# A four-layer graph network on one core: the last 14 groups of the first node pass moved from the loop of layer 1's second half into the loop of layer 2's destination terms

## The chip, the cores and the metric

The kernel runs on one core of a Trainium2 chip. The metric is the time of one execution on the device in microseconds (us); the median over the runs shown is compared. The kernel has no other core to wait for, so everything that follows is about five engines of one core: TensorE (PE), VectorE (DVE), ScalarE (ACT), GpSimd (POOL) and the DMA queue of SyncE (SP).

## The reference, cut to what matters

```python
x = layernorm(x + L0(x, src, dst))          # graph convolution + linear on [conv, x]
x = layernorm(x + L1(x, src, dst))          # graph convolution, relu
x = layernorm(x + L2(x, edges, edge_attr))  # batch norm over edges, segment mean, batch norm over nodes
x = layernorm(x + L3(x, edges, weight))     # weighted messages, linear
# L2: h = elu(bn(cat[x[src], edge_attr] @ W1 + b1)); agg = segment_mean(h, dst)
#     z = cat[x, agg] @ W2 + b2;  out = elu(bn(z))    <- the bn needs sums over all 50,000 nodes
```

There are 50,000 nodes of 128 features and 12,500 edges, so most nodes receive no edge. For such a node layers 0 and 1 need nothing but the node's own row: a product with a matrix, a layer norm, an addition and a second layer norm. The batch norm of layer 2 over the nodes needs the sum and the second moments of these rows (a Gram matrix, x^T x), corrected for the nodes that do receive edges.

## The kernel before, in words

All work goes by groups of 7 tiles of 128 rows (`G = 7`), 896 rows of 128 features, 448 KB. The nodes are `NG = 56` groups, the edges `EG = 14` groups. Each engine runs a program of its own, in the order in which it is written, and the programs meet only in semaphore waits (`wait(engine, step, count)`). Nothing is reordered at run time.

**The first node pass** (`p1_...`) handles one group of nodes in these steps, named by their semaphores:

- SP loads the transposed rows (`p1_load`), PE adds a bias and multiplies by `wM` (`p1_mm`, lines 720 and 779, into the PSUM tile `pX` or `pY`).
- `p1_first`: ACT sums the squares of each row (7 activations, L1063, with an accumulator read after each) and takes the root (L1076). DVE inverts it (L1597) and scales and shifts the rows (7 instructions, L1604), which ends step `s`.
- `p1_second`: ACT sums the squares of the result (L1063) and takes the root (L1086). DVE inverts (L1597), masks (L1612, L1617) and scales (7 instructions, L1619), which ends step `xm`.
- SP stores the rows (`p1_store`), PE adds their Gram product to `acc` (`p1_gram`, L785).

Before the change the 56 groups are spread in four lots of 14: one lot in a loop of its own (`loop_b`), one in the loop of layer 0's edges (`loop_c`), one in the loop of layer 1's first half (`loop_d`) and the last one in **the loop of layer 1's second half** (`loop_e`). That loop has 14 turns, one for each group of edges. In a turn POOL gathers 7 x 128 rows of the layer-1 sums into `GS[:, u]` (two buffers, L600 and L604), DVE adds them to the rows and normalises them (L1734, L1738, L1710, L1717, then the reciprocal L1597 of ACT's root L1198, then L1726), PE transposes the result and multiplies it (L880, L872) and ACT copies and squares the product (L1203, L1209, L1210). POOL may refill a buffer when DVE has passed L1749 of the turn that used it.

After it come a batch norm over the edges and the loop of layer 2's messages (`loop_f`), and then **the loop of layer 2's destination terms** (`loop_g`), again 14 turns. In a turn of it:

- DVE scales the group's sums, loaded by SP (L1840, step `sc`); PE makes `pX` from a stored tile and these sums (L872, then 7 products with the identity, L946, step `zd`); ACT copies `pX` and squares it (L1329, L1330).
- POOL gathers 7 x 128 rows of sums into `GS[:, u]`; DVE scales them (L1845); PE makes `pZ` from `YS` and these rows (L872, L946, step `zs`); ACT copies `pZ` (L1333).

Behind the loop DVE copies the finished Gram matrix out of `acc` (L1850), PE multiplies it (L966), and the batch norm over the nodes follows (L1756 to L1768). The next loops need its result.

Of the kernel before, what the change touches and what calls it, by code (L numbers as in the profile page):

```python
# [39 lines left out]
D = 128  # L40
G = 7
NODES, EDGES = 50000, 12500
NT = 392
NG = NT // G
# [58 lines left out]
def build(nc, x, xT, edge_attr_T, dst1, src, weight, W_conv_T, b_conv, W_aggr, b_aggr, W_l1, b_l1,  # L103
# [7 lines left out]
    with ctx:  # L111
# [87 lines left out]

        def elu_exp(u):  # L200
            return scratch((10, 11)[u])
# [164 lines left out]
        def _(sp):  # L366
# [22 lines left out]
            def p1_store(q, u):  # L389
                wait(sp, p1["xm"], p1["xm"].done(q))  # L390
                sp.dma_start(x2_dram[bass.ds(q, 1), :, :].rearrange("a p (k f) -> p (a k) f", k=G), masked(u)[:, :, 0:D]).then_inc(p1_st[u], 16)
# [65 lines left out]
            with sp.Fori(0, EG // 2) as i:  # L457
                for u in (0, 1):
# [3 lines left out]
                    agg_store(1, q, i, u, D)  # L462
            boundary(1, D)
# [4 lines left out]
            def loop_e(q, i, u, more):  # L468
                if more:
                    ea_load(q + 1, 1 - u)  # L470
                    p1_load(q + (3 * EG + 3), 1 - u)
                p1_store(q + 3 * EG, u)
# [6 lines left out]
            wait(sp, p1["gram"], p1["gram"].prev(NG))  # L479
            for u in (0, 1):  # L480
                sp.wait_ge(p1_x[u], 16 * (NG // 2 + 1))
# [232 lines left out]
        def _(pe):  # L714
# [67 lines left out]
            def p1_gram(q, u):  # L782
                wait(pe, p1["xm"], p1["xm"].done(q))
                for k in range(G):
                    last = mm(acc[:, 0, 0:D + 1], masked(u)[:, k, 0:D], masked(u)[:, k, 0:D + 1], start=False, stop=False, skip_group_check=True)  # L785
# [57 lines left out]
            def agg_and_p1(n, w):  # L843
# [4 lines left out]
                def body(q, i, u, more):  # L848
# [3 lines left out]
                    if n == 1 and more:  # L852
# [23 lines left out]
            def loop_e(q, i, u, more):  # L876
# [5 lines left out]
                if more:  # L882
                    p1_mm(q + (3 * EG + 2), i + (3 * (EG // 2) + 1), u)
# [5 lines left out]
                if more:  # L889
                    p1_gram(q + (3 * EG + 1), 1 - u)  # L890


            p1_mm(3 * EG + 1, 3 * (EG // 2), 1)
            p1_gram(3 * EG, 0)
            each_group(pe, loop_e)
            wait(pe, p1["s"], p1["s"].prev(NG + 1))
# [52 lines left out]
            def loop_g(q, i, u, more):  # L949
# [10 lines left out]
                add_rows(pZ, lambda k: GS[:, u, k, 0:D]).then_inc(s4["zs"].sem, 1)  # L960


            each_group(pe, loop_g)
# [91 lines left out]
        def _(act):  # L1055
# [10 lines left out]
            def p1_first(q, u, of=pX):  # L1066
# [5 lines left out]
                square_sums(tiles(of), scratch(2 + u), SS1, p1["sq"])  # L1072
# [5 lines left out]
            def p1_second(q, h, u):  # L1078
# [925 lines left out]
```

## Time and profile before

| what | value |
|---|---|
| median of 3 runs | 1801.18 us (1800.66 to 1808.26) |
| the profiled execution's own time | 1803.62 us |
| its span | 1801.6 us |
| busy: PE, DVE, ACT, POOL | 66%, 67%, 59%, 56% of the span |
| loop of layer 1's second half, from the first to the last copy L1203 | 672.4 to 857.5 us |
| loop of layer 2's destination terms, from the first to the last scaling L1845 | 1087.9 to 1215.3 us |

The last two rows are from the two lines' instructions in the trace, which give the first and the last start of each. Such a stretch is 13 turns. No engine is busy all the time over the span; which one sets the pace has to be read stage by stage.

### The profile page before, as it was taken

What the parts mean: (1) busy time and instruction counts of PE and PEld (TensorE: products, weight loads), DVE (VectorE), ACT (ScalarE), POOL (GpSimd) and SP (SyncE); (2) the same over time, 40 slices, a digit from 0 to 9 for tenths busy, and PEclk for the clock granted to TensorE, in tenths of its full rate; (3) what the DMA queues carried; (4) which work ended last, traced back from release to release, by engine and by line L of the source; (5) the groups of instructions that cost most, each with busy time, mean ns of one, the idle gap of its engine ahead of it and who ended that gap; (6) DMA issues with size and microseconds to landing.
All of it is one profiled execution on the core that took longest, in us unless ns stands there. A gap on an engine that the chain in (4) does not pass through costs nothing. (4 is left out here: it accounts for less than half of the span.)

```text
span 1801.6 us, 31884 instructions
## 1 busy us (share of the span) xinstructions
PE 1180.7 (66%) x6930; PEld 929.8 (52%) x6930; DVE 1214.3 (67%) x4359; ACT 1064.2 (59%) x4475; POOL 1004.1 (56%) x915
## 2 busy tenths in 40 slices
PE   2775664788477737777666647777977778785420
PEld 1443454777466634555455535556865565564420
DVE  6665455776388848777588862325669899997750
ACT  0332454788388825555577742227868688888960
POOL 4673677000666335443666506761158799994775
PEclk9988667899599968877688978888999899997555
DMA  3111454465255534443365546651259555554321
GB/s 111 52 47 36 143 155 133 124 175 165 61 165 163 151 107 131 133 130 112 98 176 171 165 133 185 199 161 55 78 192 340 186 166 178 165 173 135 96 73 37
DMA packets 267233, 245.58 MB, mean 136 GB/s; under 512 B 21170, under 2 KB 229950, under 8 KB 267186
## 3 DMA queue, kind: packets, MB, share of 16 engines
q1 hardware_dynamic: 245106, 207.24, 37.8%
q0 software_dynamic: 22080, 37.82, 7.5%
q8 instruction: 15, 0.25, 0.1%
q14 instruction: 32, 0.26, 0.0%
HBM read 145.88 MB, written 100.37 MB: 137 GB/s over the span
## 5 line engine op out<-in xcount | busy, mean ns | idle before, releaser
L604 POOL DMA_INDIRECT GS<-sums,IX x294 | 290.8, 989 | 117.4 <-issue 85.5
L604 POOL DMA_INDIRECT GS<-in_x,IX x196 | 200.9, 1025 | 75.9 <-issue 52.2
L1063 ACT ACTIVATE WK<-WK 128x128 f32<-128x128 f32 x490 | 143.8, 295 | 38.1 <-issue 18.3
L680 POOL TENSOR_SCALAR WK<-WK,bn2c 128x896 f32<-128x896 f32 x58 | 146.2, 2521 | 8.1 <-ACT WK L1398 8.1
L672 POOL TENSOR_TENSOR GS<-WK,pn 128x896 f32<-128x896 f32 x56 | 129.9, 2320 | 33.9 <-DVE WK L1914 30.8
L1063 ACT ACTIVATE WK<-pX 128x128 f32<-128x128 f32 x350 | 91.0, 290 | 68.3 <-DVE XM L1619 44.6
L708 POOL DMA_INDIRECT out<-YS,OUTI x98 | 102.5, 1046 | 49.1 <-issue 28.3
L634 POOL DMA_INDIRECT sums<-LR,REPI x4 | 4.1, 1024 | 222.1 <-issue 140.8
L779 PEld LDWEIGHTS pX<-wM,WK 128*128 128x128 f32 x700 | 110.2, 247 | 24.6 <-issue 24.6
L779 PE MATMUL pX<-wM,WK 128*128 128x128 f32 x700 | 121.7, 342 | 0.0
L785 PE MATMUL acc<-XM 128*128 128x129 f32 x392 | 64.8, 331 | 84.6 <-DVE XM L1619 84.3
L604 POOL DMA_INDIRECT GS<-lookup_dram,IX x98 | 94.5, 965 | 38.6 <-issue 27.2
L785 PEld LDWEIGHTS acc<-XM 128*128 128x128 f32 x392 | 59.8, 240 | 90.8 <-DVE XM L1619 90.5
L1604 DVE SCALAR_TENSOR_TENSOR WK<-pX,small,cB 128x128 f32<-128x128 f32 x350 | 95.0, 343 | 1.8
L720 PE MATMUL pX<-bias,ones 3*128 3x512 bf16 (+1 forms) x128 | 44.2, 433 | 74.9 <-ACT WK L1274 42.9
L1063 ACT ACTIVATION_READ_ACCUMULATOR WK<-WK 128x1 f32 x490 | 91.7, 187 | 0.0
L1845 DVE TENSOR_SCALAR GS<-GS,RC 128x128 f32<-128x128 f32 x98 | 21.5, 296 | 95.3 <-DMA GS<-sums,IX 95.3
L1597 DVE RECIPROCAL small<-small 128x7 f32<-128x7 f32 x141 | 27.6, 196 | 78.7 <-ACT small L1076 36.5
L1063 ACT ACTIVATION_READ_ACCUMULATOR WK<-pX 128x1 f32 x350 | 78.0, 223 | 0.0
L794 PE MATMUL pY<-WK 128*128 128x128 f32 x392 | 53.4, 292 | 26.6 <-DVE WK L1695 26.6
L1897 DVE SCALAR_TENSOR_TENSOR WK<-WK 128x896 f32<-128x896 f32 x57 | 62.1, 1090 | 7.2 <-ACT WK L1370 7.2
L1127 ACT ACTIVATE YS<-pZ 128x896 f32 x14 | 12.8, 918 | 88.9 <-PE pZ L765 88.9
(357 smaller groups left out, 3914.7 us busy)
## 6 DMA issues: line engine op xcount, KB each, us to landing
WK<-x_dram SPq DMA_DIRECT2D x60, 448.0 KB, 3.8
WK<-in_xT SPq DMA_DIRECT2D x58, 448.0 KB, 4.6
out<-GS SPq DMA_DIRECT2D x56, 448.0 KB, 3.2
sums<-PT SPq DMA_DIRECT2D x42, 448.0 KB, 3.1
x_dram<-XM SPq DMA_DIRECT2D x32, 448.0 KB, 4.8
x_dram<-WK SPq DMA_DIRECT2D x28, 448.0 KB
WK<-sums SPq DMA_DIRECT2D x28, 448.0 KB
sums<-PT SPq DMA_DIRECT2D x14, 462.0 KB, 4.0
```

The lines of the kernel that those rows point to most:

```text
L604: pool.indirect_dma_start(GS[:, u, k, 0:width], None, rows_of, bass.IndirectOffsetOnAxis(ap=IX[:, u, k:k + 1], axis=0)).then_inc(gathered[ ...
L672: pool.tensor_tensor(GS[:, u, :, 0:D], scratch(10 + u), pn[:, u, 4, :].unsqueeze(2).broadcast_to([P, G, D]), ALU.mult)\
L680: pool.tensor_scalar(scratch(2 + u), scratch(6 + u), bn2c[:, 1:2], None, ALU.add).then_inc(p2["xb"].sem, 1)
L708: pool.indirect_dma_start(out, bass.IndirectOffsetOnAxis(ap=OUTI[:, t:t + 1], axis=0), YS[:, t, :], None, bounds_check=NODES - 1, oob_is_e ...
L720: mm(to[:, a * D:b * D].rearrange("p (k f) -> p k f", f=D), ones3[0:3, :], row_parts[0:3, :].unsqueeze(1).broadcast_to([3, b - a, D]), sta ...
L779: last = mm(tiles(to)[:, k, :], WK[:, u, k * P:(k + 1) * P], wM[:, :], start=False, stop=True, skip_group_check=True)
L785: last = mm(acc[:, 0, 0:D + 1], masked(u)[:, k, 0:D], masked(u)[:, k, 0:D + 1], start=False, stop=False, skip_group_check=True)
L794: last = mm(pYt[:, k, :], scratch(M)[:, k, :], scratch(EQF)[:, k, :], start=True, stop=True)
L1063: last = A(junk[:, k, 0:D], src_t[:, k, :], ACT.Square, accum_out=ss[:, k:k + 1])
L1597: dve.reciprocal(r, sd).then_inc(st.sem, 1)
L1604: last = stt(out=scratch(2 + u)[:, k, :], in0=tiles(of)[:, k, :], scalar=R1[:, k:k + 1], in1=cB[:, :], op0=ALU.mult, op1=ALU.add)
L1897: stt(out=scratch(4 + u), in0=scratch(4 + u), scalar=1.0, in1=scratch(2 + u), op0=ALU.min, op1=ALU.add)\
```

## The change

The last 14 groups of the first node pass (42 to 55) leave the loop of layer 1's second half and go, one to a turn, into the loop of layer 2's destination terms. There the product goes into `pY`, the rows lie in other scratch slots (`rows_g`), and the second masked buffer is a part of `PT` (`masked_g`). With group 42 gone, the turn of layer 1's first half that prepared it loses that piece as well. In the loop of layer 1's second half, ACT's root for the next group (`s2_first`) now stands ahead of the wait for the product and of its copy and square. Before the loop of destination terms SP now loads the transposed rows of groups 42 and 43 ahead of that loop's own first loads.

```diff
@@ SyncE, destination terms @@
+                if not isinstance(q, int):
+                    p1_load(q + (3 * EG + 2), u)
                 wait(sp, d2["zc"], d2["zc"].done(q))
                 sp.dma_start(zdT_dram[...], flat(d2_zT(u))).then_inc(d2_st[u], 16)
+                p1_store(q + 3 * EG, u, masked_g)
+
+            wait(sp, d1["s"], d1["s"].prev(EG))
+            p1_load(3 * EG, 0)
+            p1_load(3 * EG + 1, 1)
 
             d2_load(0, 0)
             sp.wait_ge(bd_sc, 48)
             d2_sums(0, 0)
@@ TensorE, layer 1's second half @@
                 last.then_inc(s2["xT"].sem, 1)
-                if more:
-                    p1_mm(q + (3 * EG + 2), i + (3 * (EG // 2) + 1), u)
...
                 columns(pZ, ((w1a, flat(YS[:, span(q), :])), (w1b, WK[:, 10 + u, :]))).then_inc(s2["z1"].sem, 1)
-                if more:
-                    p1_gram(q + (3 * EG + 1), 1 - u)
@@ TensorE, destination terms @@
                 add_rows(pZ, lambda k: GS[:, u, k, 0:D]).then_inc(s4["zs"].sem, 1)
+                if not first:
+                    p1_gram(q + (3 * EG - 1), 1 - u, masked_g)
+                if more:
+                    p1_mm(q + (3 * EG + 1), i + (3 * EG // 2 + u), 1 - u, pY)
+
+            wait(pe, d1["T2c"], d1["T2c"].done(EG - 1))
+            p1_mm(3 * EG, 3 * EG // 2, 0, pY)
+            each_lagged(pe, loop_g)
+            p1_gram(NG - 1, 1, masked_g)
@@ ScalarE, layer 1's second half @@
                 if more:
-                    p1_second(q + (3 * EG + 1), i + (3 * EG // 2 + u), 1 - u)
+                    s2_first(q + 1)
                 wait(act, s2["z1"], s2["z1"].done(q))
                 hold(act)
                 if more:
                     A(Z[:, span(q), :], pZt, ACT.Copy, accum_out=col(S1, q)).then_inc(s2["zc"].sem, 1)
                     A(scratch(6), pZt, ACT.Square, accum_out=col(S2, q)).then_inc(s2["sq"].sem, 1)
-                    s2_first(q + 1)
-                    p1_first(q + (3 * EG + 2), u)
@@ ScalarE, destination terms @@
                 A(scratch(6), pXt, ACT.Square, accum_out=col(S2, q)).then_inc(d2["sq"].sem, 1)
+                p1_first(q + 3 * EG, u, pY, rows_g)
                 wait(act, s4["zs"], s4["zs"].done(q))
                 hold(act)
                 A(Z[:, span(q), :], pZt, ACT.Copy).then_inc(s4["zc"].sem, 1)
+                p1_second(q + 3 * EG, u, rows_g)
@@ VectorE, layer 1's second half @@
-                    p1_this(3, q, i, u)
                     invert(s2["r"], q, R3, SD3, s2["sqrt"])
...
-                    p1_next(3, q, u)
@@ VectorE, destination terms @@
                     last.then_inc(d2["sc"].sem, 1)
+                    p1_first(q + 3 * EG, u, pY, rows_g)
                     wait(dve, gathered[u], i * (16 * G) + (5 * 8 * G * EG + 16 * G))
...
                     last.then_inc(s4["sc"].sem, 1)
+                    p1_second(q + 3 * EG, i + 3 * (EG // 2), u, rows_g, masked_g)
```

On ACT, in the loop of layer 1's second half, the program of one turn read as follows before (`small<-MV` is the root for the next group, `WK,small` are the square sums of the node pass).

```order
L1203 ISA
L1203 ACTIVATE YS<-pY 128x896
L330 REGISTER_ALU x2
L1063 ACTIVATE WK,small<-WK 128x128 x7
L1086 ACTIVATE small<-small,eps_ln 128x7
L1209 ISA
L1209 ACTIVATE Z,S<-pZ 128x896
L1210 REGISTER_ALU
L1210 ACTIVATE WK,S<-pZ 128x896
L330 REGISTER_ALU x2
L1198 ACTIVATE small<-MV,eps_ln 128x7
```
The same turn of the changed kernel on ACT is this.

```order
L1221 ISA
L1221 ACTIVATE YS<-pY 128x896
L339 REGISTER_ALU x2
L1216 ACTIVATE small<-MV,eps_ln 128x7
L1227 ISA
L1227 ACTIVATE Z,S<-pZ 128x896
L1228 REGISTER_ALU
L1228 ACTIVATE WK,S<-pZ 128x896
```
The root for the next group has moved from behind the copy and the square of `pZ` to a place ahead of them, and the node pass is gone.

On ACT, in the loop of layer 2's destination terms, the first turn of the loop's body was this before.

```order
L330 ISA
L1329 ISA
L1329 ACTIVATE WK,S<-pX 128x896
L1330 REGISTER_ALU
L1330 ACTIVATE WK,S<-pX 128x896
L1333 ISA
L1333 ACTIVATE Z<-pZ 128x896
```
The same place in the changed kernel is this.

```order
L1343 ACT_TABLE_LOAD
L1343 ACTIVATE WK,S<-pX 128x896
L1344 REGISTER_ALU
L1344 ACTIVATE WK,S<-pX 128x896
L339 REGISTER_ALU x2
L1080 ACTIVATE WK,small<-pY 128x128 x7
L339 REGISTER_ALU
L1093 ACT_TABLE_LOAD
L1093 ACTIVATE small<-small,eps_ln 128x7
L1348 ISA
L1348 ACTIVATE Z<-pZ 128x896
L1080 ACTIVATE WK,small<-WK 128x128 x7
```
Two loads of a function table stand in it now, one ahead of the copy of `pX` and one ahead of the root. They are in the body of a loop of 6 iterations of two turns each and only in the first of the two. The last two turns stand behind that loop and have none.

On DVE, in the loop of destination terms, the end of the scaling of the loaded sums and the start of the scaling of the gathered rows read like this before.

```order
L1840 TENSOR_SCALAR WK<-WK,RCD 128x128
L1840 ISA
L1840 TENSOR_SCALAR WK<-WK,RCD 128x128
L330 ISA
L1845 REGISTER_ALU
L1845 TENSOR_SCALAR GS<-GS,RC 128x128
L1845 REGISTER_ALU
```
In the changed kernel the first norm of the node pass stands between the two scalings.

```order
L1860 TENSOR_SCALAR WK<-WK,RCD 128x128
L339 REGISTER_ALU x2
L1616 RECIPROCAL small<-small 128x7
L1623 SCALAR_TENSOR_TENSOR WK<-pY,small,cB 128x128 x7
L339 ISA
```
Behind the scaling of the gathered rows, and ahead of the next turn's scaling of the sums, stands the second norm.

```order
L1866 TENSOR_SCALAR GS<-GS,RC 128x128
L1616 RECIPROCAL small<-small 128x7
L1631 ISA
L1631 TENSOR_TENSOR small<-small,MASK 128x7
L339 ISA
L1636 COPY XM<-MASK 128x7
L1638 TENSOR_SCALAR XM<-WK,small 128x128 x7
L1860 ISA
L1860 TENSOR_SCALAR WK<-WK,RCD 128x128
```
What moved: before, the next turn's L1840 followed directly on L1845. Now the reciprocal, the masks and seven more instructions of the node pass stand between them.

## Rows read from the trace of the kernel before

**Rows 1.** Two stretches: length; busy PE, PEld, DVE, ACT, POOL; clock, DMA share, GB/s.
```profile
672.37:857.45 185.08, 133.27 (x585) 92.74 (x583) 142.46 (x620) 98.01 (x468) 85.57 (x97) 0.82 0.41 126
1087.87:1215.25 127.38, 94.77 (x468) 68.43 (x468) 37.55 (x182) 36.69 (x65) 89.55 (x103) 0.89 0.60 184
```
**Rows 2.** Waits in layer 1's second half: total, times, longest.
```profile
POOL IX L600 <- DVEq L1749: 47.2, 11, 5.8
```
**Rows 3.** Waits in the loop of destination terms, with the same columns.
```profile
DVE GS L1845 <- DMA GS<-sums,IX: 89.8, 13, 10.5
```
**Rows 4.** Timeline of a turn, layer 1's second half: start, duration, engine, line, idle before.
```profile
740.11 1.92 DVE L1734 SCALAR_TENSOR_TENSOR GS<-GS,ND,blB 128x128 f32<-128x128 f32 x7
740.30 0.31 ACT L1063 ACTIVATE WK<-WK 128x128 f32<-128x128 f32 x1 [0.33 <-DVE WK L1604]
...
742.60 0.30 ACT L1086 ACTIVATE small<-small,eps_ln 128x7 f32<-128x7 f32 x1
...
745.02 0.66 DVE L1717 BATCH_NORM_AGGREGATE MV<-ST 128x2 f32<-128x6 f32 x7 [0.15 <-DVE ST L1710]
...
745.60 0.17 DVE L1597 RECIPROCAL small<-small 128x7 f32<-128x7 f32 x1
...
746.42 1.54 DVE L1619 TENSOR_SCALAR XM<-WK,small 128x128 f32<-128x128 f32 x7
...
749.23 0.30 ACT L1198 ACTIVATE small<-MV,eps_ln 128x7 f32<-128x7 f32 x1
749.42 0.28 ACT L1063 ACTIVATE WK<-pX 128x128 f32<-128x128 f32 x1
...
749.87 1.88 DVE L1726 TENSOR_SCALAR WK<-GS,MV,small 128x128 f32<-128x128 f32 x7
...
751.48 0.30 ACT L1076 ACTIVATE small<-small,eps_ln 128x7 f32<-128x7 f32 x1
...
752.06 0.19 POOL L600 COPY IX<-POSI 128x7 int32 x1 [4.16 <-DVEq L1749]
752.23 1.90 DVE L1604 SCALAR_TENSOR_TENSOR WK<-pX,small,cB 128x128 f32<-128x128 f32 x7
```
**Rows 5.** Timeline: first addition L1734, last normalisation L1726 of that loop.
```profile
659.12 1.93 DVE L1734 SCALAR_TENSOR_TENSOR GS<-GS,ND,blB 128x128 f32<-128x128 f32 x7 [14.83 <-DMA GS<-sums,IX]
...
854.03 1.88 DVE L1726 TENSOR_SCALAR WK<-GS,MV,small 128x128 f32<-128x128 f32 x7
```
**Rows 6.** Timeline, destination terms: POOL begins a gather, DVE scales the gathered rows.
```profile
1086.16 0.20 POOL L600 COPY IX<-POSI 128x7 int32 x1
...
1097.54 1.55 DVE L1845 TENSOR_SCALAR GS<-GS,RC 128x128 f32<-128x128 f32 x7 [6.75 <-DMA GS<-sums,IX]
```
**Rows 7.** Timeline: first work of the loop of destination terms.
```profile
1079.34 3.32 PE L872 MATMUL pX<-WK,w2a 128*128 128x512 f32 x4 [6.71 <-DMA WK<-xdT_dram]
...
1080.88 1.57 DVE L1840 TENSOR_SCALAR WK<-WK,RCD 128x128 f32<-128x128 f32 x7 [7.75 <-DMA WK<-sums]
```
**Rows 8.** Timeline: PE and ACT in turns of that loop.
```profile
1131.58 3.35 PE L946 MATMUL pZ<-ident,GS 128*128 128x128 f32 x14 [5.23 <-DVE GS L1845]
...
1137.09 1.73 PE L946 MATMUL pX<-ident,WK 128*128 128x128 f32 x14
...
1139.02 0.92 ACT L1329 ACTIVATE WK<-pX 128x896 f32<-128x896 f32 x1 [2.96 <-PE pX L946]
...
1139.93 0.91 ACT L1330 ACTIVATE WK<-pX 128x896 f32<-128x896 f32 x1
```
**Rows 9.** Timeline: Gram matrix copied and multiplied behind that loop.
```profile
1216.63 0.28 DVE L1850 COPY WK<-acc 128x129 f32<-128x129 f32 x1
...
1218.43 0.39 PE L966 MATMUL pX<-w2a,WK 128*128 128x128 f32 x2
```
**Rows 10.** Groups by line: table loads of ACT in the first loop.
```profile
L1120 ACT ACT_TABLE_LOAD x7 | 9.0, 1283 | 28.5 <-DMA GS<-in_x,IX 28.4
```
**Rows 11.** Timeline of ACT around one table load.
```profile
191.03 1.28 ACT L1076 ACT_TABLE_LOAD   x1
```

More of the change, by code:

```diff
@@ L456, in _ @@
             boundary(0, CW)
-            with sp.Fori(0, EG // 2) as i:
+            with sp.Fori(0, EG // 2 - 2) as i:
                 for u in (0, 1):
@@ L462, in _ @@
                     agg_store(1, q, i, u, D)
+            for q in range(EG - 4, EG):
+                if q + 2 * EG + 3 < 3 * EG:
+                    p1_load(q + 2 * EG + 3, 1 - q % 2)
+                p1_store(q + 2 * EG, q % 2)
+                agg_store(1, q, q // 2, q % 2, D)
             boundary(1, D)
@@ L477, in _ @@
             sp.wait_ge(bd_sc, 32)
-            wait(sp, p1["gram"], p1["gram"].prev(NG))
+            wait(sp, p1["gram"], p1["gram"].prev(3 * EG))
             for u in (0, 1):
-                sp.wait_ge(p1_x[u], 16 * (NG // 2 + 1))
+                sp.wait_ge(p1_st[u], 16 * (3 * EG // 2))
             def d1_load(q):
@@ L851, in body @@
                     agg_sums(n, q)
-                    if n == 1 and more:
+                    if n == 1 and not isinstance(q, int):
                         next_rows(q, i, u)
@@ L947, in add_rows, with loop_g @@
                 return last
-            def loop_g(q, i, u, more):
+            def loop_g(q, i, u, first, more):
                 wait(pe, d2["sq"], d2["sq"].prev(q))
@@ L1064, in square_sums, with p1_first @@
                 last.then_inc(st.sem, 1)
-            def p1_first(q, u, of=pX):
+            def p1_first(q, u, of=pX, rows=rows_p1):
                 wait(act, p1["xm"], p1["xm"].prev2(q))
@@ L1071, in p1_first @@
                 hold(act)
-                square_sums(tiles(of), scratch(2 + u), SS1, p1["sq"])
+                square_sums(tiles(of), rows(u), SS1, p1["sq"])
                 wait(act, p1["sq"], p1["sq"].done(q))
@@ L1081, in p1_second @@
                 hold(act)
-                square_sums(scratch(2 + u), scratch(JUNK), SS2, p1["sq2"])
+                square_sums(rows(u), scratch(JUNK), SS2, p1["sq2"])
                 wait(act, p1["sq2"], p1["sq2"].done(q))
@@ L1177, in loop_d @@
                 s1_norm(q)
-                p1_first(q + (2 * EG + 1), 1 - u)
+                if more:
+                    p1_first(q + (2 * EG + 1), 1 - u)
                 if not first:
@@ L1333, in loop_g @@
                 A(Z[:, span(q), :], pZt, ACT.Copy).then_inc(s4["zc"].sem, 1)
+                p1_second(q + 3 * EG, u, rows_g)
+            wait(act, h1["s1"], h1["s1"].prev(EG))
+            wait(act, h1["hw"], h1["hw"].prev(EG))
+            wait(act, ag["mmP"], ag["mmP"].prev(3 * EG))
             each_group(act, loop_g)
@@ L1597, in invert, with p1_first @@
                 dve.reciprocal(r, sd).then_inc(st.sem, 1)
-            def p1_first(q, u, of=pX):
+            def p1_first(q, u, of=pX, rows=rows_p1):
                 wait(dve, p1["s"], p1["s"].prev(q))
@@ L1603, in p1_first, with p1_second @@
                 for k in range(G):
-                    last = stt(out=scratch(2 + u)[:, k, :], in0=tiles(of)[:, k, :], scalar=R1[:, k:k + 1], in1=cB[:, :],
+                    last = stt(out=rows(u)[:, k, :], in0=tiles(of)[:, k, :], scalar=R1[:, k:k + 1], in1=cB[:, :],
                                op0=ALU.mult, op1=ALU.add)
                 last.then_inc(p1["s"].sem, 1)
-            def p1_second(q, h, u):
+            def p1_second(q, h, u, rows=rows_p1, to=masked):
                 wait(dve, p1["xm"], p1["xm"].prev(q))
@@ L1616, in p1_second @@
                 hold(dve)
-                dve.tensor_copy(masked(u)[:, :, D], MASK[:, span(q)])
+                dve.tensor_copy(to(u)[:, :, D], MASK[:, span(q)])
                 for k in range(G):
-                    last = ts(masked(u)[:, k, 0:D], scratch(2 + u)[:, k, :], RM[:, k:k + 1], None, ALU.mult)
+                    last = ts(to(u)[:, k, 0:D], rows(u)[:, k, :], RM[:, k:k + 1], None, ALU.mult)
                 last.then_inc(p1["xm"].sem, 1)
@@ L1696, in loop_d @@
                 last.then_inc(ag["m"].sem, 1)
-                p1_next(2, q, u)
+                if more:
+                    p1_next(2, q, u)
                 wait(dve, ag["m"], ag["m"].done(q + EG))
@@ L1774, in _ @@
             wait(dve, s2["sq"], s2["sq"].prev(EG))
-            wait(dve, p1["s"], p1["s"].prev(NG + 1))
+            wait(dve, p1["s"], p1["s"].prev(3 * EG))
             group_sums()
@@ L1833, in _ @@
             link(tt(RCD[:, :], RCD[:, :], REP[:, :], ALU.mult))
+            wait(dve, d1["x2"], d1["x2"].prev(EG))
+            dve.wait_ge(ag_st[0], 16 * (3 * EG // 2))
             with dve.Fori(0, EG // 2) as i:
```

36 lines of the change are left out of this document (18 added, 18 removed).

## The prediction

> **What bounds the kernel now.** I read the busy time of the two loops that the change touches, then the waits in each, and then the timeline of single turns, instruction by instruction. The share of busy time over the whole span does not help here, since the two loops have different limits.
>
> In the loop of layer 1's second half 13 turns take 185.1 us, 14.2 us each, and DVE is busy for 142.5 us of them [rows 1]. POOL, which gathers two buffers ahead, waits 47 us in 11 turns for DVE to release a buffer [rows 2]. So DVE's program sets the pace, and work taken off DVE is worth something until POOL's gathers bind. In the loop of destination terms 13 turns take 127.4 us, 9.8 us each; DVE is busy for 37.6 us and ACT for 36.7 [rows 1], and DVE waits 90 us for gathered rows [rows 3]. Here POOL's gathers set the pace, and DVE and ACT look free for more than half the time. The question is whether a turn can use that free time. Busy time can't answer it; the order of the waits can.
>
> **What the first loop gains.** A turn of DVE without the node pass: from the start of the addition to the end of the aggregates is 745.68 - 740.11 = 5.57 us; then comes ACT's root of 0.30 with some 0.1 us ahead of it; from its end to the end of the normalisation 751.75 - 749.53 = 2.2 [rows 4]. Together 8.2, say 8.4 us with the hops. The root can't be late any more: it now stands ahead of ACT's copy and square, which is all that this part of the change does; before, it ended 3.8 us after the aggregates [rows 4]. The gathers are slower than that. From POOL's first step of a gather to DVE's first use of the rows is 1097.54 - 1086.16 = 11.4 us [rows 6]. A buffer goes through gather, DVE's 8.4 us and a hop of 0.3 us to POOL (751.75 to 752.06 [rows 4]) before it is filled again, 20.1 us for two turns, so 10.05 a turn; the gathers alone allow 9.8. The loop's first addition stays at 659.12 and its last normalisation ended at 855.91 [rows 5], 196.8 us later. In its place: one turn of 9.7, twelve of 10.05 and DVE's 8.4, 138.7 us. **Gain 58 us.** In layer 1's first half only one group's preparation falls away at the loop's end, beside other work; I count nothing.
>
> **What the second loop loses.** I follow one turn through the programs as the change writes them. DVE scales the sums (a); PE adds them to `pX` (b); ACT copies and squares `pX` (c) and only then does the node pass's square sums and root (d); DVE inverts and norms (e) and only then scales the gathered rows (f); PE adds them to `pZ` (g); ACT waits for `pZ`, copies it (h), and only then does the second square sums and root (i); DVE does the second norm (j), and only then the next turn's scaling (a). Each step waits for the one named before it, on another engine, and DVE and ACT have no other turn's work to put in between. The free time of DVE and ACT is not filled: the turn becomes the sum of its steps.
>
> Steps a and f take 1.55 us each [rows 6, 7]. Steps b and g take 0.05 to PE, 1.73 for the seven products at the full clock and 0.20 to ACT, 1.98 each; step c takes 0.91 to the square, 0.91 for it and 0.1 behind it, 1.9 [rows 8]. Step d is 751.78 - 749.42 = 2.36, step e 754.13 - 751.78 = 2.35 [rows 4]. Step h is 0.92, the size of the copy in [rows 8]. Step i is 742.90 - 740.30 = 2.60, and step j 0.22 to DVE and then from 745.60 to 747.96, 2.58 [rows 4].
>
> The sum is 19.8 us. Then the clock. After 5.2 us without work PE ran the seven products in 3.35 us, the rate of 1.2 GHz, where 1.73 is that of 2.4 GHz [rows 8]. In the new turn PE has the product for `pZ` done 1.7 us after b and then idles for some 6 us until f is done, so g costs 1.6 us more: **21.4 us a turn**. Behind g, PE has to do the Gram product of the group before, the product of the next group and the first product of the next turn, before a is done 7.9 us later. At the slow rate the first is 3.35, then the clock should be up and the rest takes about 2.6 and 1.7 (half the 3.32 of [rows 7]), 7.6 us, so this just fits and b stays at the full clock.
>
> Fourteen turns take 299.6 us. The table loads stand on the same path: 6 iterations with two each, at 1.283 us [rows 10], 15.4 us. The one load in [rows 11] stands behind square sums and ahead of the root, as here. The load takes no time elsewhere, so nothing covers it. The Trainium skill (ScalarE: Activation LUTs, What ACT_TABLE_LOAD costs) says that every switch to another set costs a drain of 1380 ns beside the load's 1283 ns. By that rule the twelve switches would cost an estimated 31.9 us and the forecast would be 16.5 us higher. By the trace only the load shows, and I keep the load's own time.
>
> At the start, the rows of groups 42 and 43 go onto the queue ahead of the loop's own two transfers. Those landed 1.5 us apart, at 1079.34 and 1080.88 [rows 7], so two more delay the first scaling by some 3 us; PE has the product of group 42 to do first, at the slow clock, one more: 4 us. Bounds are 0 (the queue had room) and 7. At the end, the last Gram product (1.73 to 3.35, I take 2.6), the copy and PE's product follow the last `xm`: 3.6 us. From the first scaling to the end of that product it was 1218.82 - 1080.88 = 137.9 us [rows 7, 9]. It becomes 299.6 + 15.4 + 3.6 + 4 = 322.6. **Loss 185 us.** POOL's gathers vanish from the path, for 21 us a turn are twice what they need, and so do SP's loads, which are issued a turn ahead. The batch norm's table load goes and the wait for the last store comes, both beside the batch norm.
>
> Sum: 185 - 58 = 127 us. The profiled execution took 1803.6 us for a span of 1801.6, 2.4 us above the median of the runs, 1801.2. 1803.6 + 127 is 1931, and on the median's scale **1928 us**.
>
> **Rivals.** *Turns overlap after all (faster).* If the waits left room, the busiest program would set the pace: for ACT 1.9 + 2.36 + 0.92 + 2.60 + 1.1 for tables, 8.9 us, for DVE 1.55 + 2.35 + 1.55 + 2.36, 7.8, both below the 9.8 of the gathers. The second loop would stay as it is, with 7 us at its ends, and the kernel would take 1801 + 7 - 58 = 1750. For it speaks all the idle time in [rows 1]; against it that DVE's next scaling stands behind the second norm of the same turn. The sign turns where a turn of the second loop is under 9.8 + 51/14 = 13.4 us.
>
> *PE stays at the slow clock.* Behind g the three pieces would take 3.35 + 4.2 + 3.3, 10.9 us, 3 more than there is, and b 1.6 more: 26.0 us a turn and 1928 + 14 x 4.6 = 1992 us. For it speaks that the idle stretch comes in every turn; against it that such a turn leaves PE busy most of the time, and that the clock was 0.89 with PE busy for 94.8 of 127.4 us [rows 1].
>
> *PE keeps the full clock.* 19.8 us a turn, 1906 us. The idle stretch of each turn speaks against it.
>
> *The first loop doesn't shorten,* since the gathers with DVE behind them take longer than in the loop they are measured in: at 12 us a turn 23 us of the gain are lost, 1951; if nothing is gained, 1986.
>
> **How the numbers follow.** Forecast (the serial turn at 20.6 to 23 us, 1915 to 1955) 0.62; slow clock, in part or whole (1955 to 1992) 0.14; full clock (1895 to 1915) 0.12; first loop gains less than half 0.06; overlap 0.06, which is 0.04 faster, 0.01 the same and 0.01 slower. The range of 8 in 10 is 1895 to 1972: below it lies the overlap, above it most of the slow clock and of the loop without gain. About 0.5% (9 us) is what a measurement of this kernel can tell from no change. Slower has 0.95, the same 0.01, faster 0.04.
>
> **What would show it.** In the changed kernel's profile the copy of `pX` on ACT should start every 21.4 us, 24 where the tables are loaded (a turn with loads and one without, 45.4 us a pair); DVE should wait for ACT's roots and not for gathered rows; POOL should wait for PE; the normalisation in the first loop should start every 10 us, with DVE waiting for gathers. I am wrong if the second loop's turn is under 18 us or over 25, or if the next scaling on DVE starts before the second norm's end.

## The result and the profile after

The changed kernel takes **1927.05 us** (median of 4 runs, 1924.95 to 1932.89), and the kernel before 1804.72 us in the 4 runs of this comparison (1800.66 to 1810.38). The ratio is **1.0672**, with a 95% interval from 1.0639 to 1.0706. The profiled execution took 1924.95 us for a span of 1923.2 us.

These are the two loops of the changed kernel, from the first to the last copy of `YS` (L1221) and from the first to the last copy of `pX` (L1343), 13 turns each. The columns are those of [rows 1].

```profile
667.70:803.10 135.40, 74.00 (x195) 38.13 (x195) 91.90 (x388) 39.85 (x79) 87.12 (x96) 0.80 0.30 88
1034.90:1317.00 282.10, 162.88 (x842) 128.06 (x842) 88.22 (x416) 108.52 (x466) 88.48 (x101) 0.80 0.39 120
```
The turn of layer 1's second half is 10.42 us, where it was 14.24. The turn of the destination terms is 21.70 us, where it was 9.80. In the second loop no engine is busy for 60% of the time: PE is at 58%, DVE at 31%, ACT at 38%, POOL at 31%. Nobody is the bottleneck here, so everybody waits in turn. The waits from 1045 to 1316 us say for whom (total, times, longest):

```profile
POOL IX L618 <- PE pZ L957: 138.5, 12, 13.8
ACT Z L1348 <- PE pZ L957: 93.5, 13, 7.5
DVE small L1616 <- ACT small L1103: 93.1, 13, 7.4
PE pZ L957 <- DVE GS L1866: 90.0, 12, 9.0
DVE small L1616 <- ACT small L1093: 87.9, 12, 8.8
ACT WK L1343 <- PE pX L957: 41.4, 7, 6.0
```
DVE waits for ACT's two roots, ACT for PE's two products, PE for DVE's scaling. Such a chain of waits that closes from one turn to the next is called a ring below. The wait for gathered rows, 89.8 us in [rows 3], is gone, and POOL waits for PE instead. The timeline of one turn without table loads shows the ring link by link (start, duration, engine, line, idle before):

```profile
1141.04 1.54 DVE L1860 TENSOR_SCALAR WK<-WK,RCD 128x128 f32<-128x128 f32 x7
...
1142.63 1.83 PE L957 MATMUL pX<-ident,WK 128*128 128x128 f32 x14 [2.21 <-DVE WK L1860]
...
1144.67 0.92 ACT L1343 ACTIVATE WK<-pX 128x896 f32<-128x896 f32 x1 [5.95 <-PE pX L957]
...
1148.52 0.30 ACT L1093 ACTIVATE small<-small,eps_ln 128x7 f32<-128x7 f32 x1
...
1149.09 1.90 DVE L1623 SCALAR_TENSOR_TENSOR WK<-pY,small,cB 128x128 f32<-128x128 f32 x7
1150.91 1.45 DVE L1866 TENSOR_SCALAR GS<-GS,RC 128x128 f32<-128x128 f32 x7
...
1152.42 3.25 PE L957 MATMUL pZ<-ident,GS 128*128 128x128 f32 x14 [6.45 <-DVE GS L1866]
...
1155.95 0.92 ACT L1348 ACTIVATE Z<-pZ 128x896 f32 x1 [7.13 <-PE pZ L957]
...
1159.05 0.30 ACT L1103 ACTIVATE small<-small,eps_ln 128x7 f32<-128x7 f32 x1
...
1160.30 1.47 DVE L1638 TENSOR_SCALAR PT<-WK,small 128x128 f32<-128x128 f32 x7
1161.69 1.44 DVE L1860 TENSOR_SCALAR WK<-WK,RCD 128x128 f32<-128x128 f32 x7
...
1165.19 1.28 ACT L1343 ACT_TABLE_LOAD   x1 [5.85 <-PE pX L957]
```
From one scaling of the sums to the next it is 1161.69 - 1141.04 = 20.65 us, and each link (one step with its hop to the next engine) in between starts when the one ahead of it is done (ACT's square, its square sums and DVE's reciprocals are left out here). The next turn has two table loads and lasts 23.10 us (1184.79 - 1161.69).

In the first loop DVE now waits for gathered rows, which it did not have to before, and ACT's root waits only for DVE's aggregates:

```profile
ACT small L1216 <- DVE MV L1737: 68.6, 13, 8.0
...
DVE GS L1754 <- DMA GS<-sums,IX: 28.5, 12, 5.1
```
Its first addition and its last normalisation stand here in the timeline, the counterparts of [rows 5]:

```profile
657.19 1.93 DVE L1754 SCALAR_TENSOR_TENSOR GS<-GS,ND,blB 128x128 f32<-128x128 f32 x7 [14.84 <-DMA GS<-sums,IX]
...
799.98 1.89 DVE L1746 TENSOR_SCALAR WK<-GS,MV,small 128x128 f32<-128x128 f32 x7
```
The first scaling of the second loop and its last Gram product, with the product that uses it, are the counterparts of [rows 7, 9]:

```profile
1029.97 1.55 DVE L1860 TENSOR_SCALAR WK<-WK,RCD 128x128 f32<-128x128 f32 x7 [12.09 <-DMA WK<-sums]
...
1334.10 3.38 PE L803 MATMUL acc<-PT 128*128 128x129 f32 x14 [3.69 <-DVE PT L1638]
...
1337.92 0.80 PE L983 MATMUL pX<-w2a,WK 128*128 128x128 f32 x2 [0.44 <-DVEq L1873]
```
**The account of the two spans.** The first loop begins 1.9 us earlier. From its first addition to its last normalisation it takes 801.87 - 657.19 = 144.7 us instead of 196.8, a gain of 52.1. From there to the first scaling of the second loop it is 228.1 us instead of 225.0, 3.1 more. From that scaling to the end of the product it is 1338.7 - 1030.0 = 308.7 us instead of 137.9, a loss of 170.8. That makes 119.9 us. The spans differ by 121.6; the other 1.7 us lie elsewhere, 0.4 of them in the batch norm behind the loop.

### The profile page after: what moved, and what is told of

It is laid out like the page before. It is cut to its first block and busy times, and to the rows that moved or that the text cites. A ratio compares the mean times of both kernels' runs of the same rounds, so it can differ in the third digit from the quotient of the medians.

```text
span 1923.2 us, 31776 instructions
## 1 busy us (share of the span) xinstructions
PE 1186.2 (62%) x6914; PEld 932.2 (48%) x6914; DVE 1209.4 (63%) x4351; ACT 1077.5 (56%) x4471; POOL 999.5 (52%) x915
## 5 line engine op out<-in xcount | busy, mean ns | idle before, releaser
L957 PE MATMUL pZ<-ident,GS 128*128 128x128 f32 x196 | 46.8, 432 | 105.3 <-DVE GS L1866 105.3
L1080 ACT ACTIVATE WK<-pX 128x128 f32<-128x128 f32 x245 | 63.7, 288 | 67.8 <-DVE XM L1638 44.1
L957 PEld LDWEIGHTS pZ<-ident,GS 128*128 128x128 f32 x196 | 42.9, 330 | 113.9 <-DVE GS L1866 113.9
L618 POOL COPY IX<-POSI 128x7 int32 x42 | 8.0, 190 | 165.4 <-PE pZ L957 138.5
L708 POOL CAST WK<-EQ 128x896 f32 x14 | 13.1, 933 | 124.1 <-PE pZ L823 92.6
L797 PEld LDWEIGHTS pX<-wM,WK 128*128 128x128 f32 x490 | 67.7, 220 | 15.6 <-issue 15.6
L797 PE MATMUL pX<-wM,WK 128*128 128x128 f32 x490 | 75.2, 314 | 0.0
L738 PE MATMUL pX<-bias,ones 3*128 3x512 bf16 x98 | 32.5, 417 | 61.9 <-ACT WK L1288 45.3
L1348 ACT ACTIVATE Z<-pZ 128x896 f32 (+1 forms) x14 | 12.8, 917 | 100.6 <-PE pZ L957 100.6
```

The source lines that it names most:

```text
L797: last = mm(tiles(to)[:, k, :], WK[:, u, k * P:(k + 1) * P], wM[:, :], start=False, stop=True, skip_group_check=True)
L957: last = mm(to[:, k * P:(k + 1) * P], rows_(k), ident[:, :], start=False, stop=True, skip_group_check=True)
L1080: last = A(junk[:, k, 0:D], src_t[:, k, :], ACT.Square, accum_out=ss[:, k:k + 1])
```

## The experiments

Differences to the changed kernel are given from the medians. The kernels were run in three lots, in which the kernel before had medians of 1807.68, 1804.78 and 1802.84 us, so a difference of a few us between lots says little; the ratios are those to the kernel before in the same lot.

### The table loads taken out

```diff
@@ ScalarE, ahead of the loop of destination terms @@
+            act.preload_act_table_set("sqrt_and_others")
             wait(act, h1["s1"], h1["s1"].prev(EG))
```


> The changed kernel with the square root's function table loaded once, ahead of the loop of destination terms, so that the 12 loads inside that loop are gone. Theory: the loop's turn is a chain of steps and the loads stand on it, so the kernel gets faster by 12 x 1.283 = 15.4 us, less up to 1.3 us if the one load ahead of the loop isn't hidden: about 1911 us where the changed kernel has 1927. Rival 1: something covers the loads (ACT isn't on the path in these turns): no change. Rival 2: a switch costs a drain beside the load, 2.66 us each: 31.9 us less, about 1895 us.

It takes 1913.68 us (1911.90 to 1915.60), ratio 1.0589 [1.0560, 1.0619]: 13.4 us less than the changed kernel. The trace has no table load in the loop, and the copies of `pX` come every 20.58 us instead of 21.70, 14.5 us over 13 turns; 11 of the 12 loads lie between the first and the last of these copies, 14.1 us. In the changed kernel the loads are these (groups by line: busy, mean ns of one, idle before):

```profile
L1343 ACT ACT_TABLE_LOAD x6 | 7.7, 1283 | 44.8 <-PE pX L957 44.8
L1093 ACT ACT_TABLE_LOAD x6 | 7.7, 1283 | 0.7
```
So the loads cost about their own time and nothing beside it, and other work covered little or none of it. The Trainium skill (ScalarE: Activation LUTs, What ACT_TABLE_LOAD costs) adds a drain of 1380 ns to the load's 1283 ns at each switch, an estimated 31.9 us for twelve. This run shows less than half of that.

### One link taken out of the ring, on ACT

```diff
@@ ScalarE, destination terms @@
                 p1_first(q + 3 * EG, u, pY, rows_g)
+                p1_second(q + 3 * EG, u, rows_g)
                 wait(act, s4["zs"], s4["zs"].done(q))
                 hold(act)
                 A(Z[:, span(q), :], pZt, ACT.Copy).then_inc(s4["zc"].sem, 1)
-                p1_second(q + 3 * EG, u, rows_g)
```


> The changed kernel, but in a turn of the loop of destination terms ACT does the second root of the node pass ahead of its wait for pZ and the copy of pZ. This takes the scaling of the gathered rows, PE's addition to pZ and the copy (1.5, 3.5 and 0.8 us) out of the chain between the two roots. Theory A, only the chain through DVE and ACT counts: the turn falls from 20.6 to about 15.2 us, 75 us less in all. Theory B, PE becomes the bound: from the addition to pX over ACT and DVE to the addition to pZ (1.8 + 0.2 + 1.8 + 2.4 + 2.1 + 1.5 + 3.3 us), then the Gram product, the next group's product and the next product for pX (6.0 us) PE has a chain of its own of about 19.1 us: the turn falls by 1.5 us only, about 20 us in all, to 1907 us. I expect B.

It takes 1903.97 us (1901.79 to 1905.08), ratio 1.0535 [1.0506, 1.0564]: 23.1 us less, 20.05 us a turn. The second norm no longer waits for the scaling of the rows, the addition to `pZ` and its copy, which are 1.51 + 3.53 + 0.82 = 5.9 us of the serial turn. Only 1.65 us of them come back. The timeline of PE and ACT shows what holds the turn now:

```profile
1140.99 1.72 PE L957 MATMUL pX<-ident,WK 128*128 128x128 f32 x14
...
1142.93 0.92 ACT L1343 ACTIVATE WK<-pX 128x896 f32<-128x896 f32 x1 [6.38 <-PE pX L957]
...
1150.68 3.36 PE L957 MATMUL pZ<-ident,GS 128*128 128x128 f32 x14 [6.45 <-DVE GS L1866]
...
1153.83 3.11 PE L803 MATMUL acc<-XM 128*128 128x129 f32 x14
...
1160.51 1.72 PE L957 MATMUL pX<-ident,WK 128*128 128x128 f32 x14
```
From the addition to `pZ` PE works without a pause through the Gram product, the product of the next group and the columns of `pX` to the end of the addition to `pX`, 1162.23 - 1150.68 = 11.55 us. Then ACT's copy, square, square sums and root and DVE's norm and scaling take from 1142.71 to 1150.68, 7.97 us, until PE may add to `pZ` again. That is a second ring of 19.5 us in this turn, just inside the first one of 20.65. In the changed kernel PE still had room ahead of the addition to `pX`: it waited there for DVE's scaling of the sums, 20.3 us in 13 turns, 1.56 a turn (the row of L957 with `pX` under the experiment with PE filled). Now it has none, and about that much came back. In the turns shown the Gram product also took 3.11 us here, where it took 1.73 in the changed kernel (at 1155.50).

### The same on DVE

```diff
@@ VectorE, destination terms, a turn @@
+            scale_sums(0, 0, 0)
...
                 p1_first(q + 3 * EG, u, pY, rows_g)
                 scale_rows(q, i, u)
+                if more:
+                    scale_sums(q + 1, i + u, 1 - u)
                 p1_second(q + 3 * EG, i + 3 * (EG // 2), u, rows_g, masked_g)
```
`scale_sums` and `scale_rows` are the two scalings, with their waits, written as functions; the scaling of the sums at the head of a turn is gone.

> The changed kernel, but DVE scales the next turn's sums ahead of the second norm of the node pass (for all turns but the first, whose sums are scaled before the loop). This cuts the chain from turn to turn that the prediction named: the next addition to pX no longer waits for the second norm. Theory A, only the chain through ACT and DVE counts: the turn falls from 20.6 to about 14.8 us, 80 us less. Theory B, PE's own chain (addition to pX, ACT, DVE, addition to pZ, Gram product, next group's product, next product for pX, some 19 us) takes its place at once: the turn falls by some 1.6 us, 20 to 25 us less in all, about 1904 us, the same as with the copy put last. I expect B.

It takes 1907.38 us (1904.76 to 1909.76), ratio 1.0561 [1.0543, 1.0579]: 19.7 us less, 19.84 us a turn. The second root and the second norm are out of the ring, 2.58 + 2.34 = 4.9 us of the serial turn, and the turn stops at the same place as with the link on ACT. Two cuts at different places with much the same small gain fit one other chain that holds both. PE's wait for the scaling of the sums, 20.3 us in 13 turns, is gone from the list of waits, and its wait for the scaling of the rows is what it was (99.0 in 13 turns):

```profile
PE pZ L957 <- DVE GS L1865: 99.1, 13, 9.0
```

### PE kept at work through its idle stretch

```diff
@@ TensorE, destination terms @@
                 columns(pZ, ((w2a, flat(YS[:, span(q), :])),), stop=False)
+                for _ in range(21):
+                    mm(acc[:, 1, 0:P], ident[:, :], ident[:, :], start=True, stop=True, skip_group_check=True)
                 wait(pe, s4["sc"], s4["sc"].done(q))
```
The 21 products go to a part of `acc` that nothing reads.

> The changed kernel with 21 more products of the identity with itself into an unused part of acc on PE, between the product for pZ and the wait for the scaled gathered rows in the loop of destination terms. They lie in PE's idle stretch of 6 to 9 us and are thrown away (about 5.2 us at the full clock). Theory: the addition to pZ is slow (3.35 us, not 1.73) only because PE idled ahead of it, so it falls to about 1.8 to 2.5 us and the kernel gets 15 to 22 us faster, about 1908 us. Rival: the addition is slow for another reason, or it isn't on the path: no change, or slower by what the fill overlaps.

It takes 1921.41 us (1916.77 to 1926.17), ratio 1.0635 [1.0614, 1.0656]: 5.6 us less where 15 to 22 were expected, and the intervals of the two ratios overlap, so even the 5.6 us are not clear. The two additions in 13 turns of the changed kernel, and then of this one (L957 in both; groups by line: busy, mean ns of one, idle before):

```profile
L957 PE MATMUL pZ<-ident,GS 128*128 128x128 f32 x182 | 43.5, 432 | 99.0 <-DVE GS L1866 99.0
...
L957 PE MATMUL pX<-ident,WK 128*128 128x128 f32 x182 | 23.8, 282 | 20.3 <-DVE WK L1860 20.3
```
```profile
L957 PE MATMUL pX<-ident,WK 128*128 128x128 f32 x182 | 32.5, 349 | 26.4 <-DVE WK L1862 26.4
L957 PE MATMUL pZ<-ident,GS 128*128 128x128 f32 x182 | 30.3, 333 | 35.6 <-DVE GS L1868 35.6
```
The additions to `pZ` got 13.2 us shorter and those to `pX` 8.7 us longer. The timeline of PE in this kernel shows how it goes:

```profile
1071.04 1.83 PE L957 MATMUL pZ<-ident,GS 128*128 128x128 f32 x14 [1.76 <-DVE GS L1868]
1080.59 3.33 PE L957 MATMUL pX<-ident,WK 128*128 128x128 f32 x14 [2.42 <-DVE WK L1862]
...
1094.42 3.25 PE L957 MATMUL pZ<-ident,GS 128*128 128x128 f32 x14 [4.31 <-DVE GS L1868]
1105.17 1.83 PE L957 MATMUL pX<-ident,WK 128*128 128x128 f32 x14 [2.19 <-DVE WK L1862]
...
1210.26 3.35 PE L957 MATMUL pX<-ident,WK 128*128 128x128 f32 x14 [2.22 <-DVE WK L1862]
...
1296.97 1.83 PE L957 MATMUL pX<-ident,WK 128*128 128x128 f32 x14 [2.22 <-DVE WK L1862]
```
The same fourteen instructions take 1.83 us at the full clock of 2.4 GHz and 3.25 to 3.36 at 1.2 GHz. That the addition to `pZ` is slow because of the idle time ahead of it fits: in 9 turns of 14 the fill left 1.5 to 2.9 us of idle time and it took 1.83 us, in the other five it left 3.8 to 4.3 and it took 2.8 to 3.4. But the slow stretch then often fell on the next addition, which had been fast in the changed kernel. How long the chip stays at which level is not settled by this. For the prediction's term it is enough that 1.4 to 1.5 us a turn are lost there and that they are not won back by work of this kind.

### Both scalings ahead of the second norm

```diff
@@ VectorE, destination terms, a turn @@
+            scale_sums(0, 0, 0)
+            scale_rows(0, 0, 0)
...
                 p1_first(q + 3 * EG, u, pY, rows_g)
+                if more:
+                    scale_sums(q + 1, i + u, 1 - u)
+                    scale_rows(q + 1, i + u, 1 - u)
                 p1_second(q + 3 * EG, i + 3 * (EG // 2), u, rows_g, masked_g)
```


> The changed kernel, but DVE scales the next turn's sums and the next turn's gathered rows ahead of the second norm of the node pass. PE's addition to pZ then waits for no root of the same turn. The chain left is: next group's product, product and addition for pX, ACT's copy, square and square sums, DVE's first norm: 2.4 + 1.7 + 1.7 + 0.2 + 1.8 + 2.4 + 2.1 = 12.4 us a turn, 1.2 more on average for the table loads. Theory: 8 us less a turn, 115 us less in all, about 1812 us, and PE at a higher granted clock. Rival: something else holds the turn near 19 us (the gathers, or the loads that SP issues only after the last store).

It takes 1838.08 us (1834.21 to 1840.99), ratio 1.0177 [1.0157, 1.0198]: 89 us less, 15.25 us a turn. Now both rings are cut, since PE's two additions of a turn have their rows ready before the node pass of that turn begins. 115 us less and a turn of 13.6 with the table loads were expected. PE waits 41.3 us in 13 turns ahead of the next group's product, since it may start it only when DVE's norm has released `pY`, and after that wait it runs slowly:

```profile
1144.00 0.90 PE L738 MATMUL pY<-bias,ones 3*128 3x512 bf16 x2 [4.59 <-DVE WK L1623]
1144.83 3.35 PE L797 MATMUL pY<-wM,WK 128*128 128x128 f32 x14
```
In the changed kernel the product of L797 follows on other work of PE and takes 1.83 us (at 1157.63).

### The product placed in the gap, and no table loads

```diff
@@ TensorE, destination terms @@
                 add_rows(pX, lambda k: scratch(3 + u)[:, k, :]).then_inc(d2["zd"].sem, 1)
+                if not first:
+                    p1_mm(q + 3 * EG, i + 3 * (EG // 2), u, pY)
...
-                if more:
-                    p1_mm(q + (3 * EG + 1), i + (3 * EG // 2 + u), 1 - u, pY)
```
With both scalings ahead and the table loaded once, as above.

> As the kernel with both scalings ahead, and PE does a group's product of the node pass behind the addition to pX of the same turn, beside ACT's copy and square, and the root's table is loaded once ahead of the loop. Theory: PE's own work (11 us at the full clock) or ACT's (about 10) sets the turn, 11.2 us; with the first loop's gain of some 50 us the kernel ends at 1775 to 1785 us, faster than the kernel before and than the one with the root's move alone (0.993 of before). Rival: a turn with that much work on all engines and the gathers under it runs at 13 us or more; then it is level with the kernel before.

It takes 1815.90 us (1811.34 to 1821.21), ratio 1.0069 [1.0046, 1.0091], 13.23 us a turn, where 11.2 was expected. PE's clock is 0.99 from 1060 to 1180 us. The miss has a name in the waits of that stretch, one that was small or absent so far (6.2 us in 4 turns with the sums' scaling ahead alone):

```profile
DVE WK L1859 <- DMA WK<-sums: 32.8, 10, 7.6
```
It points to SP's queue. In each turn SP issues the store of the masked rows, which waits for the second norm, ahead of the loads for the next turn:

```profile
1104.72 1.50 DVE L1639 TENSOR_SCALAR XM<-WK,small 128x128 f32<-128x128 f32 x7
...
1106.39 0.57 SPq L400 DMA_DIRECT2D x_dram<-XM  x1
...
1107.86 0.82 SPq L527 DMA_DIRECT2D WK<-sums  x1
```
With the scalings drawn ahead, those loads are on the path. That the transfers themselves are slow was the rival; the next experiment decides between the two.

### The stores one turn later

```diff
@@ SyncE, destination terms @@
-                if not isinstance(q, int):
+                if not isinstance(q, int) or q < 2:
                     p1_load(q + (3 * EG + 2), u)
...
                 sp.dma_start(zdT_dram[...], flat(d2_zT(u))).then_inc(d2_st[u], 16)
-                p1_store(q + 3 * EG, u, masked_g)
+                if not first:
+                    p1_store(q + (3 * EG - 1), 1 - u, masked_g)
...
-            p1_load(3 * EG, 0)
-            p1_load(3 * EG + 1, 1)
             d2_load(0, 0)
             sp.wait_ge(bd_sc, 48)
             d2_sums(0, 0)
+            p1_load(3 * EG, 0)
+            p1_load(3 * EG + 1, 1)
+            each_lagged(sp, loop_g)
+            p1_store(NG - 1, 1, masked_g)
```
On PE the product of group 42 is now made in turn 0 as well. The rest is as in the version before. Of these edits only the store acts in every turn; the others concern the first turns.

> As the kernel with both scalings ahead, the group's product beside ACT's copy and one table load, where the turn of the destination terms was 13.2 us with DVE waiting 2 to 3 us in each for the loaded sums. In it SP puts the store of a group's rows one turn later, so that it no longer waits for the second norm before it issues the next turn's loads, and the first two loads of the loop come ahead of those of groups 42 and 43. Theory: SP's queue was late, the wait goes, the turn falls to about 11.3 us and the kernel to 1785 to 1790 us, faster than the kernel before. Rival: the transfers themselves are slow (some 200 GB/s moved in that loop), the turn stays near 13 us and the kernel is level with the one before.

It takes **1772.52 us** (5 runs, 1767.07 to 1775.08), ratio **0.9816** [0.9793, 0.9838]: 154.5 us less than the changed kernel and 1.8% less than the one before. 1785 to 1790 us were expected. The windows (the columns of [rows 1]), and the first of its waits:

```profile
1035.20:1172.90 137.70, 132.41 (x845) 100.70 (x844) 87.29 (x410) 97.30 (x456) 92.03 (x105) 1.00 0.84 251
```
```profile
DVE GS L1865 <- DMA GS<-sums,IX: 26.1, 11, 5.2
```
The turn is 10.59 us, PE is busy for 96% of it at a clock of 1.00, and DVE waits for gathered rows again, as in [rows 3]. The loop holds the same instructions of the node pass as in the changed kernel. What cost 11 us a turn was their order, and for 1.1 us of it the table loads. DVE's wait for the loaded sums is gone from the list, while the loop moved 251 GB/s, more than the 212 of the version before from 1060 to 1180 us. So slow transfers did not hold that version. The kernel before with the root's move alone took 1789.34 us in the same lot (last experiment), so the node pass in its new place, in this order, is worth another 16.8 us.

### The root's move alone, and the node pass's move alone

In the kernel before, the root for the next group goes ahead of the wait for the product; in the changed kernel it goes back.

```diff
@@ the kernel before, ScalarE, layer 1's second half @@
                     p1_second(q + (3 * EG + 1), i + (3 * EG // 2 + u), 1 - u)
+                    s2_first(q + 1)
                 wait(act, s2["z1"], s2["z1"].done(q))
...
                     A(scratch(6), pZt, ACT.Square, accum_out=col(S2, q)).then_inc(s2["sq"].sem, 1)
-                    s2_first(q + 1)
                     p1_first(q + (3 * EG + 2), u)
@@ the changed kernel, ScalarE, layer 1's second half @@
-                if more:
-                    s2_first(q + 1)
                 wait(act, s2["z1"], s2["z1"].done(q))
...
                     A(scratch(6), pZt, ACT.Square, accum_out=col(S2, q)).then_inc(s2["sq"].sem, 1)
+                    s2_first(q + 1)
```
The root alone:

> The kernel before with one edit: in layer 1's second half ACT's root for the next group stands ahead of its wait for pZ's product and of the copy and the square. The node pass stays in that loop. DVE waited 22.5 us in 12 turns for this root. Theory: the wait goes, the turn falls from 14.2 to 12.5 us and the kernel is 18 to 25 us faster than before, about 1782 us. Rival: ACT's square sums of the node pass, now behind the copies by the length of the wait for the aggregates, are late for DVE instead, and little is gained (under 8 us).

The node pass alone:

> The changed kernel with the root back behind the copy and the square of pZ in layer 1's second half; the groups of the node pass are moved as in the change. Theory: DVE then waits for a root that comes behind PE's product and two copies, the loop's turn is 11 to 12.5 us instead of 10.4, and the kernel is 10 to 25 us slower than the changed one, about 1942 us. Rival: the gathers set the pace and cover the late root: no difference to 1927 us.

The root alone takes 1794.29 us (1791.47 to 1799.26), ratio 0.9927 [0.9899, 0.9954], 13.39 us a turn instead of 14.24, and 1789.34 in the next experiment. 18 to 25 us were expected, with a turn of 12.5. DVE's wait for this root, 22.5 us in 12 turns before, is gone, but DVE now waits 19.9 us in 12 turns for the node pass's first root (L1076), where it was 2.6. The node pass alone takes 1970.93 us (1965.94 to 1974.13), ratio 1.0903 [1.0867, 1.0938]: **43.9 us more** than the changed kernel, where 10 to 25 were expected, and 13.48 us a turn in this loop. So with the root left behind the square, taking the whole node pass out of the first loop gains only 10 us (14.24 to 13.48 a turn), because that loop becomes a ring too. One turn of it in the timeline:

```profile
733.67 0.30 ACT L1216 ACTIVATE small<-MV,eps_ln 128x7 f32<-128x7 f32 x1
...
734.32 1.88 DVE L1745 TENSOR_SCALAR WK<-GS,MV,small 128x128 f32<-128x128 f32 x7
...
736.25 1.76 PE L898 MATMUL pY<-ident,WK 128*128 128x128 f32 x7 [4.58 <-DVE WK L1745]
...
739.39 3.35 PE L890 MATMUL pZ<-YS,w1a 128*128 x4 [1.38 <-issue]
...
741.86 0.58 DVE L1736 BATCH_NORM_AGGREGATE MV<-ST 128x2 f32<-128x6 f32 x7
...
745.46 0.92 ACT L1225 ACTIVATE Z<-pZ 128x896 f32 x1 [6.33 <-PE pZ L890]
...
747.26 0.30 ACT L1216 ACTIVATE small<-MV,eps_ln 128x7 f32<-128x7 f32 x1
```
Root, normalisation, transposition, copy, product at the slow clock, copy and square, next root: 747.26 - 733.67 = 13.59 us. The aggregates that this root needs were ready at 741.86 + 0.58 = 742.44, 4.8 us ahead of it.

### The root alone, more rounds

> The kernel before with the root's move alone once more, in five rounds beside the kernel above on the same chip. Theory: 0.993 of the kernel before again, which leaves the version with both loops changed slightly ahead of it or level.

It takes 1789.34 us (6 runs, 1787.80 to 1794.98), ratio 0.9920 [0.9900, 0.9939]. Both times the root's move by itself is worth 13 us in the kernel before. In the changed one it is worth 44 us (42 by the two ratios).

## Why the prediction was right, and where its sizes were off

The forecast was 1928 us and the measurement 1927. The mechanism is the one that it named; some of its sizes were off and partly cancelled.

**What bounds each loop: right.** Work taken off DVE shortened the first loop until the gathers bind, which is the wait for DMA of 28.5 us in the rows above. The free time of DVE and ACT in the second loop could not be used. That it can't be used *in this order* is what the experiments add: with both scalings, the product and the stores in other places the same work fits into 10.59 us.

**The first loop: 52 us instead of 58.** The step "one turn of 9.7, twelve of 10.05" was too short. The first turn was 9.7 (657.19 to 666.88). The twelve to the last addition, at 793.73, took 126.85 us, 10.57 each. The first of these was 13.2 us, with DVE waiting 5.1 us for the gather; the other eleven were 10.33. POOL starts a gather every 10.23 us (678.43 to 780.74 for ten), a little more than the 10.05, because its own gather takes 9.5 to 10.2 us and it waits 0.5 to 0.8 us for DVE in every second turn. The last step, 8.1 us, was right. The 1.9 us by which the loop begins earlier are no gain of the change: DVE's addition to `LR` ahead of layer 1's first half, in code that the change leaves alone, already starts at 452.85 us instead of 454.70.

**The root: its role was undersized.** The prediction had it as a part of the 58 us and gave it no price. In the changed kernel it carries 42 to 44 us, most of the gain of 52. Without it the ring of 13.6 us through ACT's square would have bound the loop instead of the gathers.

**The serial turn: right in kind, 20.65 us where 21.4 was predicted.** Most steps came within 0.11 us of their term: the scaling of the sums 1.59 (1.60), the addition to `pX` 2.04 (1.93), the copy and square 1.79 (1.9), the first root 2.36 (2.36), the addition to `pZ` 3.53 (3.53), the copy 0.82 (0.92), the second root 2.58 (2.60). Three were shorter by 0.26, 0.09 and 0.24: the first norm, the scaling of the rows and the second norm. On DVE the next group of instructions starts before the end that the trace shows for the one ahead of it (1149.09 + 1.90 is 1150.99, and the scaling starts at 1150.91), and the terms had added whole durations with a gap. Over 14 turns the 0.75 us make 10.5; with an end 1.0 us longer that is all but 0.4 us of the difference between the 308.7 us measured and the 318.6 predicted without the start.

**The clock: right, with more room than predicted.** All 14 additions to `pZ` took 3.25 to 3.36 us, and those to `pX` 1.83. The rival *PE stays at the slow clock* is out by these rows, and so is *PE keeps the full clock*. The margin of 0.3 us was too small, on the safe side: PE waited 0.86 to 2.22 us ahead of each addition to `pX`, since the Gram product took 1.73 to 3.10 us and not 3.35. When the prediction puts 7.6 us of PE's work against 7.9 us of the others', it has the second ring in its hands, and it drew nothing from it. It did not matter for the forecast, but whoever had used the prediction to mend the kernel would have expected 5 to 6 us a turn from one cut link and got 1.65 to 1.86.

**The table loads: right.** Twelve loads of 1283 ns, 13.4 to 14.5 us measured for 15.4 predicted.

**Start and end: right within 1 us.** From SP's load of `FR` (1011.17 us, before 1066.39) to the first scaling it took 18.8 us instead of 14.5, 4.3 more for 4 predicted. The stretch ahead of that load came out 1.2 us shorter, which makes the 3.1 of the account. The tail of 3.6 us was 1334.10 to 1338.72, 4.6.

**The rival *turns overlap*** is out with the ring in the timeline. But its figure of 1750 us for a kernel in which the second loop keeps its turn is the mark for the last version, which stays 22 us above it with 1772.52.

The sum was +127 us and the medians differ by 122.3. The prediction's scale started from the median of 1801.2 us for the kernel before, which was 1804.7 in this comparison. The gain was put 6 us too high and the loss 11 us too high, and these partly cancel to the 5 us of the sum; the 3.5 us of the scale cancel most of the rest. That 1928 met 1927.05 within 1 us is luck; the terms were good to 6 and 11 us.

## What to carry to other kernels

In this kernel the idle time of an engine was free only for work that stood behind what the other engines waited for. Before work is put into a loop, follow one turn through all programs and look for a ring: each engine's next step behind a wait for the previous engine's last. If there is one, the turn is its sum. Look for the second ring as well, since cutting one link brings only the difference between the two, and what is drawn ahead needs its loads ahead of any store that waits.

## What the runs showed of the hardware that was not expected

- Products that keep PE at work moved the slow stretch instead of ending it: 13.2 us gained on one addition, 8.7 lost on the other. The clock of a stretch depended on more than the idle time just ahead of it: the addition to `pX` took 3.35 us after 2.22 us of idle time in one turn and 1.83 after 2.22 in another.
- With PE busy for 96% of the loop its clock was 1.00 for all of the 138 us, and the same instructions needed 132.4 us of PE in 13 turns instead of 162.9.
- The two table loads stand in the first of the two turns of the body and run in each of its 6 iterations, 12 in all. One load ahead of the loop removed all twelve.
